# Eight-row sums and the curve's square on GpSimd, box sums in the order 1, 2, 4, 3

**Profile.** One profiled execution on the slowest core, in us unless ns is written; L12 is line 12 of the kernel. 1 busy time (PEld: TensorE's weight loads), 2 busy tenths in 40 slices (PEclk: granted clock), 3 DMA queues, 4 the chain that ended last, 5 costly groups with the idle time before them and its releaser, 6 DMA issues.

```text
span 847.0 us, 12892 instructions; the slowest of 8 cores (840.3 to 847.0 us)
## 1 busy us (share of the span) xinstructions
PE 698.5 (82%) x5393; PEld 673.8 (80%) x5393; DVE 595.4 (70%) x780; ACT 490.6 (58%) x501; POOL 111.2 (13%) x142
## 2 busy tenths in 40 slices
PE   5999779999889999999999889999999999500000
PEld 5999668888789999999999889999999999500000
DVE  0000259777757799999999988999999999887000
ACT  0000110000025899999999969999999999966000
POOL 2000000000000021211211111211212111143500
PEclk9999879999979999999999999999999999855555
DMA  7995004444003368576675856675775846499997
GB/s 194 286 286 181 1 1 149 155 152 152 39 26 73 79 138 162 111 151 140 142 145 113 164 111 125 134 147 120 157 143 118 168 89 112 88 153 183 167 162 128
DMA packets 42490, 113.10 MB, mean 134 GB/s; under 512 B 4768, under 2 KB 21184, under 8 KB 40384
## 3 DMA queue, kind: packets, MB, share of 16 engines
q0 software_dynamic: 16992, 61.87, 41.8%
q1 hardware_dynamic: 25440, 50.41, 19.6%
HBM read 33.63 MB, written 46.14 MB: 94 GB/s over the span
## 4 chain that ended last, share of the span: by engine, by line
PE 77%; issue 6%; ACT 4%; POOL 3%; DMA 2%; DVE 2%; SPq 1%; POOLq 0%; ACTq 0%; DVEq 0%
PE region L432 51%; PE region L404 13%; PE region L348 6%; PE region L442 3%; PE region L349 3%; POOL out L300 2%; DMA big<-in_xw 1%; ACT logs L536 1%; DMA logs<-logs 1%; SPq L240 1%; SPq L243 0%; PE region L378 0%; ACT logs L567 0%; ACT logs L580 0%; ACT logs L588 0%
## 5 line engine op out<-in xcount | busy, mean ns | idle before, releaser
L432 PE MATMUL region<-band,t 128*128 128x128 f32 x4008 | 461.4, 277 | 9.5 <-DVE t L848 9.3
L432 PEld LDWEIGHTS region<-band,t 128*128 128x128 f32 x4008 | 456.6, 193 | 10.2 <-DVE t L848 9.9
L536 ACT ACTIVATE logs<-region,col 128x1024 f32<-128x1024 f32 x64 | 68.9, 1099 | 121.9 <-PE region L432 119.8
L404 PE MATMUL region<-t,logs 128*128 128x256 f32 x488 | 105.5, 379 | 0.0
L404 PEld LDWEIGHTS region<-t,logs 128*128 128x128 f32 x488 | 92.7, 190 | 12.6
L536 ACT ACTIVATE region<-region,col 128x1024 f32<-128x1024 f32 x64 | 69.2, 1084 | 34.4 <-PE region L432 34.4
L348 PE MATMUL region<-big 128*128 128x257 f32 x256 | 79.0, 390 | 9.0 <-DMA big<-in_xw 9.0
L310 POOL DMA_DIRECT2D logs<-logs x31 | 27.0, 869 | 244.4 <-ACT logs L553 215.6
L809 DVE CUSTOM_DVE_ANT_0 big<-region,t 128x512 f32<-128x512 f32 x61 | 42.1, 690 | 22.3 <-PE region L404 22.3
L349 PEld LDWEIGHTS region<-big 128*128 128x128 f32 x256 | 49.4, 193 | 7.7
L889 DVE TENSOR_TENSOR logs<-logs 128x1024 f32<-128x1024 f32 x32 | 39.1, 1223 | 22.8 <-ACT logs L588 22.8
(11 more groups left out here) (175 smaller groups left out, 891.6 us busy)
## 6 DMA issues: line engine op xcount, KB each, us to landing
logs<-logs POOLq DMA_DIRECT2D x62, 512.0 KB, 5.4
logs<-in_xc SPq DMA_DIRECT2D x16, 1024.0 KB, 4.8
out<-big SPq DMA_DIRECT2D x32, 512.0 KB, 6.3
big<-in_xw SPq DMA_DIRECT2D x15, 1024.0 KB, 14.2
out<-logs POOLq DMA_DIRECT2D x28, 512.0 KB, 8.8
out<-big POOLq DMA_DIRECT2D x28, 512.0 KB, 26.5
big<-in_xw SPq DMA_DIRECT2D x1, 768.0 KB, 7.6
big<-in_xw SPq DMA_DIRECT2D x1, 256.0 KB, 3.3
```

The costliest lines, as they stand in the source:

```text
L404: ins = t.matmul(by_row[:, :, r, :], xt[:, n % XT_RING, at + r, jh, :], weights[:, jh, :], start=(jh == 0), stop=(jh == 1))
L432: ins = t.matmul(dst[:, j * W:(j + 1) * W], part, band[:, k, :], start=(part is parts[0]), stop=(part is parts[-1]))
L536: a.activation(dst[:, :], src[:, :], ACT.Ln, bias=col[:, EPSR:EPSR + 1]).then_inc(logged[k], 1)
```

**Starting point.**

- median of 3 runs (range): 850.72 us (848.47 to 850.87)
- the profiled execution, its span: 848.74 us, 847.0 us
- PE busy: 698.5 us (82%)
- DVE busy: 595.4 us (70%)
- ACT busy: 490.6 us (58%)
- POOL busy: 111.2 us (13%)
- chain that ended last, by engine: PE 77%, issue 6%, ACT 4%, POOL 3%

**Reference program.**

```python
x = (x - xmin) / (xmax - xmin + EPS)
measures = jnp.stack([_box_sum(x, k) for k in (2, 4, 8, 16)], axis=-1)
log_r = jnp.log(jnp.asarray(SCALES, jnp.float32))
log_m = jnp.log(measures + EPS)
lr_c = log_r - log_r.mean()
alphas = jnp.einsum('bhwcs,s->bhwc', log_m, lr_c) / jnp.sum(lr_c ** 2)
...
ols_est = alphas[..., None] * log_r
a = log_m - log_m.mean(axis=-1, keepdims=True)
b = ols_est - ols_est.mean(axis=-1, keepdims=True)
sim = (a * b).sum(-1) / (norm(a) * norm(b) + EPS)
alpha_norm = (alphas - moving_mean) / jnp.sqrt(moving_var + BN_EPS) * gamma + beta
x = x * excite[:, None, None, :]
return sim * sigmoid(alpha_norm) + (1.0 - sim) * x
```

**Change tried.**

- VectorE keeps only two blocks of four-row sums (`t4`) instead of four. A new buffer `t8` holds two blocks of eight-row sums, made by GpSimd from `t4` (the first two blocks by VectorE). Box 3 is then 8 matmuls and box 4 is 16.
- TensorE's order in a unit is box 1, box 2, box 4, box 3, transposes.
- Two of VectorE's six combining passes write PSUM in place of SBUF, so that each of the six has one operand in PSUM. Region `third_ps` is held until the last of them, `fourth` until the fifth.
- The curve is squared on GpSimd in every unit, as a plain product; before it was on VectorE in even and on ScalarE in odd units. The scales of the other two squares and an epsilon are adapted.
- ScalarE's order is logarithms 1, 2, the rest's square, logarithms 4, 3, then the first step of the inverse, then `offset`.

```diff
-LINEAR_SCALE = 1.0 / math.sqrt(20.0)
-CURVE_SCALE = 1.0 / math.sqrt(6.0)
-REST_SCALE = 1.0 / math.sqrt(30.0)
+LINEAR_SCALE = math.sqrt(6.0 / 20.0)
+REST_SCALE = math.sqrt(6.0 / 30.0)
+ROOT_EPS = 6.0 * EPS
 TINY = 1e-37
...
-        t4 = sb("t4", [W, FOURS * ROWS, CH])
+        t4 = sb("t4", [W, 2 * ROWS, CH])
+        t8 = sb("t8", [W, 2 * ROWS, CH])
...
+        def eight_row(r):
+
+            return t8[:, r % (2 * ROWS), :]
...
+            def eights(u):
+
+                for f, b, k in blocks_for(u):
+                    if b == CHUNKS:
+                        continue
+                    before = units_before_ring(f, b)
+                    if before:
+                        pool.wait_ge(boxed[2], before)
+                    pool.wait_ge(t4_ready, k + 1)
+                    a = ROWS * (b % 2)
+                    if a:
+                        g.tensor_tensor(t8[:, a:a + ROWS, :], t4[:, a:a + ROWS, :], t4[:, a - 4:a + ROWS - 4, :], ALU.add
+                                        ).then_inc(t8_ready[1], 1)
+                        continue
+                    if b == 0:
+                        g.tensor_copy(t8[:, 0:4, :], t4[:, 0:4, :]).then_inc(pool_own, pool_rows.one())
+                    else:
+                        g.tensor_tensor(t8[:, 0:4, :], t4[:, 0:4, :], t4[:, 2 * ROWS - 4:2 * ROWS, :], ALU.add
+                                        ).then_inc(pool_own, pool_rows.one())
+                    g.tensor_tensor(t8[:, 4:ROWS, :], t4[:, 4:ROWS, :], t4[:, 0:4, :], ALU.add).then_inc(t8_ready[1], 1)
+
+            def square_curve(u):
+
+                pool.wait_ge(curve_ready, u + 1)
+                q = quad[u % QUAD_RING]
+                g.tensor_tensor(q, q, q, ALU.mult).then_inc(curve_squared, 1)
...
                     second_part(y)
+                if u + 1 < UNITS:
+                    eights(u + 1)
                 if v >= 0:
                     whole_norm(v)
+                square_curve(u)
...
-            def box(u, k, dst, rows=range(ROWS)):
+            def box(u, k, dst):
 
                 f, n = of(u)
-                for j in rows:
+                for j in range(ROWS):
                     r = n * ROWS + j
                     if k == 0:
                         parts = [t2[:, (r + 1) % (2 * ROWS), :]]
+                    elif k == 1:
+                        parts = [four_row(f, r + 2)]
+                    elif k == 2:
+                        parts = [eight_row(r + 4)] if r + 4 < H else [four_row(f, q) for q in (r + 4, r) if q < H + PAST]
+                    elif r + 8 < H:
+                        parts = [eight_row(r + 8), eight_row(r)]
                     else:
-                        lags = ((2,), (4, 0), (8, 4, 0, -4))[k - 1]
-                        parts = [four_row(f, r + lag) for lag in lags if 0 <= r + lag < H + PAST]
+                        parts = [four_row(f, q) for q in (r + 8, r + 4) if q < H + PAST] + [eight_row(r)]
                     for part in parts:
                         ins = t.matmul(dst[:, j * W:(j + 1) * W], part, band[:, k, :],
                                        start=(part is parts[0]), stop=(part is parts[-1]))
-                if rows[-1] == ROWS - 1:
-                    ins.then_inc(boxed[k], 1)
+                ins.then_inc(boxed[k], 1)
 
             def turn(u):
 
@@ -452,26 +496,24 @@
                 if u:
                     pe.wait_ge(logged[1], u)
                 box(u, 1, second)
-                if n == 0:
-                    turn(u)
+                pe.wait_ge(t8_ready[0], 2)
                 if u:
-                    pe.wait_ge(d02_ready, u)
+                    pe.wait_ge(t8_ready[1], f * CHUNKS + min(n + 2, CHUNKS) - 2)
+                    pe.wait_ge(lin_ready, u)
+                box(u, 3, fourth)
+                if u:
+                    pe.wait_ge(rest_ready, u)
                 box(u, 2, third_ps)
-                if u:
-                    pe.wait_ge(d30_ready, u)
-                box(u, 3, fourth, range(ROWS // 2))
-                if n:
-                    turn(u)
-                box(u, 3, fourth, range(ROWS // 2, ROWS))
+                turn(u)
...
-                if 0 <= v < UNITS and v % 2:
-                    square_curve(v)
                 if u < UNITS:
                     log(u, 1)
                 if 0 <= v < UNITS:
                     square_rest(v)
                 if u < UNITS:
-                    offset(u)
+                    log(u, 3)
                     log(u, 2)
-                    log(u, 3)
                 if u == UNITS:
                     act.wait_ge(gate_arg, 1)
                     a.activation(gate[:, 4:6], gate[:, 2:4], ACT.Exp).then_inc(gate_exp, 1)
@@ -620,6 +654,8 @@
                 for k in range(4):
                     if w >= 0:
                         invert(w, k)
+                    if k == 0 and u < UNITS:
+                        offset(u)
...
+                    if b < CHUNKS:
+                        before = units_before_ring(f, b)
+                        if before:
+                            dve.wait_ge(boxed[1], before)
+                        if f and b == 1:
+                            dve.wait_ge(boxed[2], before)
+                        if f * CHUNKS + b - (b == 1) > 2:
+                            dve.wait_ge(t8_ready[1], f * CHUNKS + b - (b == 1) - 2)
+                    elif f:
+                        dve.wait_ge(boxed[2], f * CHUNKS)
...
                     done(d.tensor_tensor(third, third_ps[:, :], third, ALU.subtract))
                     d21 = own.now()
                     dve.wait_ge(logged[0], u + 1)
+                    dve.wait_ge(dve_done, d21)
+                    d.tensor_tensor(third_ps[:, :], q, third_ps[:, :], ALU.subtract).then_inc(d02_ready, 1)
+                    dve.wait_ge(logged[3], u + 1)
+                    d.tensor_tensor(fourth[:, :], fourth[:, :], q, ALU.subtract).then_inc(d30_ready, 1)
+                    dve.wait_ge(d02_ready, u + 1)
+                    dve.wait_ge(d30_ready, u + 1)
+                    d.scalar_tensor_tensor(q, third, 2.0, third_ps[:, :], ALU.mult, ALU.add).then_inc(curve_ready, 1)
+                    if tail:
+                        dve.wait_ge(product_ready, y + 1)
+                    d.scalar_tensor_tensor(li, fourth[:, :], 3.0, third, ALU.mult, ALU.add, accum_out=slope[:, u:u + 1]
+                                           ).then_inc(lin_ready, 1)
+                    if u == UNITS - 1:
+                        gate_sums()
                     if u >= NORM_RING:
                         dve.wait_ge(p_summed[u % NORM_RING], 16 * (u // NORM_RING))
-                    d.tensor_tensor(no, q, third_ps[:, :], ALU.subtract).then_inc(d02_ready, 1)
-                    dve.wait_ge(logged[3], u + 1)
-                    if tail:
-                        dve.wait_ge(product_ready, y + 1)
-                    d.tensor_tensor(li, fourth[:, :], q, ALU.subtract).then_inc(d30_ready, 1)
-                    dve.wait_ge(dve_done, d21)
-                    dve.wait_ge(d02_ready, u + 1)
-                    dve.wait_ge(d30_ready, u + 1)
-                    d.scalar_tensor_tensor(q, third, 2.0, no, ALU.mult, ALU.add).then_inc(curve_ready, 1)
-                    d.scalar_tensor_tensor(li, li, 3.0, third, ALU.mult, ALU.add, accum_out=slope[:, u:u + 1]
-                                           ).then_inc(lin_ready, 1)
-                    dve.wait_ge(curve_ready, u + 1)
                     dve.wait_ge(lin_ready, u + 1)
-                    d.scalar_tensor_tensor(no, no, 5.0, li, ALU.mult, ALU.add).then_inc(rest_ready, 1)
-                if now and u % 2 == 0:
-                    d.scalar_tensor_tensor(q, q, CURVE_SCALE ** 2, q, ALU.mult, ALU.mult).then_inc(curve_squared[0], 1)
+                    d.scalar_tensor_tensor(no, third_ps[:, :], 5.0, li, ALU.mult, ALU.add).then_inc(rest_ready, 1)
                 if u == UNITS - 1:
-                    gate_sums()
```

More of the change, by code:

```diff
@@ L26 @@
 EARLY = 3
-FOURS = 4
 PAST = 3
@@ L132, in mk_conv_preact @@
         iv = sb("iv", [128, 2])
-        cst = sb("cst", [128, 4])
-        C_EPS, C_TINY, C_GN = range(3)
+        cst = sb("cst", [128, 2])
+        C_EPS, C_GN = range(2)
         gate = sb("gate", [128, 8])
@@ L153, in mk_conv_preact @@
         t2_ready, t4_ready = sem("t2_ready"), sem("t4_ready")
+        t8_ready = [sem("t8_first_ready"), sem("t8_ready")]
         boxed = [sem(f"boxed{k}") for k in range(4)]
@@ L159, in mk_conv_preact @@
         rest_ready = sem("rest_ready")
-        curve_squared = [sem("curve_squared_by_dve"), sem("curve_squared_by_act")]
+        curve_squared = sem("curve_squared")
         rest_squared = sem("rest_squared")
@@ L172, in mk_conv_preact @@
         out_stored = sem("out_stored")
+        pool_own = sem("pool_own")
         late_ready, late_stored = sem("late_ready"), sem("late_stored")
@@ L209, in four_row, with units_before_ring, first_fours @@
         def four_row(f, r):
[L211 to L219, removed]
```

(73 more changed lines are left out.)

**Estimate beforehand.** It took VectorE to set the pace: 0.61 us of square off and at least 0.14 us of wait on make some 0.45 us a unit less, 32 x 0.45 = 14 us, so 836 us, between 823 and 862.

**Effect.** The edit saved 3.3% of the run time.

The changed kernel takes 821.9 us (median of 4 runs, 819.83 to 823.92) against 850.39 us before; the ratio is 0.967, with a 95% interval of 0.964 to 0.970. In some executions of some kernels here the cores of one die run at a lower clock and take some 3% longer; every time given is from the others.

What follows compares the result with a forecast made beforehand.

Steps and rivals of the forecast that it cites:

- the 5.4 us a unit: On TensorE, keeping 40 of 64 box matmuls removes 5.4 us a unit, said not to be the gain.
- VectorE's term: On VectorE, the square removed and a wait added leave some 0.45 us a unit less, 14 us over 32 units.
- 0.61 us of square: On VectorE, the curve's square of 1.22 us leaves every second unit, 0.61 us a unit.
- one wait of 0.14 us: On VectorE, the pass that overwrites PSUM must wait for the one before it, at least 0.14 us more.
- GpSimd off the path: GpSimd's two new passes a unit run under VectorE's passes and add nothing; it is busy only 15.7 us in 100.
- The strongest way to slower: TensorE gets less clock or GpSimd stretches VectorE's passes; one microsecond lost a unit gives 868 us; chance of slower 0.28.
- a slack of 1 to 2 us: Behind boxes 4 and 3: 24 matmuls, 5.4 us, and a logarithm fit under six VectorE passes, about 7 us.
- The lower clock: TensorE, idle for a third of each unit, is granted less clock, which would eat the 1 to 2 us of slack.

**Why the prediction missed.**

**What paces the kernel.** The forecast of 836 us, 14 us less than before, between 823 and 862, took VectorE as the engine that sets the pace of a unit (8 rows by 128 channels, 32 of them) already, and so counted only what left VectorE; of the 5.4 us a unit that it saw leave TensorE it said that they are not the gain. This step failed, and the measured 821.9 us lies below the range. TensorE set the pace: before, it was busy for 138.0 us in a stretch of 138, at 15.19 us a unit, and VectorE for 131.4, with waits for ScalarE of 0.48 us a unit. The main cause of the gain is the cut in box matmuls, from 64 to 40 a unit. Made alone in the old kernel (half of the matmuls of boxes 3 and 4, the rows left out missing from the sums) it took 821.4 us, as much as the whole change with its 821.9. VectorE's own path, which became the bound, is 14.71 us a unit in that run, and ScalarE is nearly as full; the 0.48 us between the two paces was not in the forecast's sum. The old trace had shown it: TensorE was busy for 100.00 us of 100, beside VectorE with 91.2, and the work of 15.19 us a unit was its own, without a gap. That the forecast had the right direction is in part luck: the term that it stood on could not have made the old kernel faster, which waited for TensorE.

**VectorE's term.** The forecast took 0.61 us of square off VectorE and put one wait of 0.14 us on, some 0.45 us a unit in all. The run with the matmul cut alone has 14.71 us a unit and the changed kernel 14.40, so the term was 0.31 us. Both parts were mis-sized. The square was counted with its length of 1.22 us, but passes that need not wait for each other start 1.13 to 1.14 us apart (549.91, 551.04 and 552.17 us in the old trace): with the square put back on VectorE and ScalarE, units of the changed kernel take 14.34 and 15.41 us in turn, 0.47 us more on average and not 0.61. The wait is a little dearer: the second combining pass starts 363.75 - 362.44 = 1.31 us after the first in the changed kernel, and 1.13 us after it before, so 0.18 us and not 0.14. 0.47 less 0.18 is 0.29, close to the 0.31.

**What the rest of the change costs.** The changed kernel with the square put back took 832.5 and 833.7 us, some 11 us more than with the square on GpSimd, and some 12 us more than the old kernel with nothing but matmuls taken away (821.4 us). The new order, the PSUM destinations and the eight-row sums on GpSimd together thus cost about what moving the square earns. The forecast had only the wait of 0.14 us for them. No run parts them further.

**The starts of the halves.** The units do the first 128 channels and then the second, and each half has a start; the forecast's sum had nothing of its own for them. 14.5 of the 27.2 us between the two profiled spans lie in the first three intervals between units (9.4 us) and in the four where the second half begins (5.1 us). In the first three VectorE and ScalarE have little to do (in the 21 us from 244 on VectorE is busy for 10.7 and TensorE for all of them), and the matmuls count: the first interval fell from 18.94 to 13.14 us, and in the run with only the matmuls cut to 12.69. Where the second half begins that run gains as much as the whole change, 4.9 us.

**GpSimd off the path.** This held, but the reason given, that GpSimd has idle time enough, is not enough. A VectorE pass with two SBUF operands and a GpSimd pass wait for each other. The square on GpSimd with the old passes, where the last two combining passes read SBUF twice, stretched the last one from 1.22 to 2.72 us and made the old kernel slower, 858.4 us; with the matmuls cut as well it took 847.3 us, not 821.4. The changed kernel is spared because each of its six passes under GpSimd's work has an operand in PSUM. With one of its two PSUM destinations moved back to SBUF the last pass took 1.81 us and the kernel 838.0 us. So the PSUM operands are what lets GpSimd take the square; with one of them gone the kernel is slower than the 832.5 and 833.7 us that it takes with the square left where it was.

**The strongest way to slower.** The forecast named a lower clock for TensorE and stretched passes of VectorE as dangers, against a slack of 1 to 2 us behind boxes 4 and 3. Its own terms (about 7 us for six passes, less 5.4 us of matmuls and a logarithm of 1.1 us) leave only some 0.5 us. The changed kernel has 1.37 us: the last logarithm ends at 375.46 us and VectorE's next first pass starts at 376.83, as box 4 already starts beside the last combining pass and not behind it.

The lower clock came true in small. The clock falls to its lower level once in most units. Over boxes 1 and 2 (5.22 us for 3.81) this costs nothing, as TensorE then waits less before boxes 4 and 3. In three units of the second half on the slowest core it comes over boxes 4 and 3 (7.22 us for 5.60), which is more than the slack; ScalarE and then VectorE run late, and the twelve steady units take 14.84 us each and not 14.40: 5.3 us that the change did not get. Three of the eight cores take 14.5 us there. This is also why VectorE's 0.31 us a unit do not show in the total against the run with only the matmuls cut, along with slower units at the two ends: 42.0 us for 39.7 from the first to the fourth, where TensorE's boxes 4 and 3 wait for VectorE's linear pass of the unit before (1.34 us in the trace), and 28.4 us for 26.3 from the 30th to the 32nd.

Eight matmuls of constants put into TensorE's wait for ScalarE raised the granted clock of a stretch in the first half from 0.93 to 0.98, but the falls that were left came over boxes 4 and 3 in 8 units, and the kernel took 829.5 us. What decides when the clock falls is open.

**What to carry to other kernels.**

Take the pace of a unit from each engine's own path before summing what a change removes: the gain of unloading the one that is always busy ends at the next path, here 15.19 to 14.71 us, and what is taken off the next one counts only after that. How long an engine waits for others in a unit (VectorE 0.48 us before) says how far that next path is. Look apart at the units in which a pipeline fills; they may be bound by one engine alone. Before a pass goes to GpSimd, see which VectorE passes will run beside it: those with two SBUF operands will wait for it, and it for them, and one operand in PSUM avoids that. Count also what the rearrangement itself costs, here about as much as the moved pass earned. A mean granted clock says little: where in the unit the lower level comes decides what it costs.

**What the runs showed of the hardware.**

- A GpSimd `tensor_tensor` of 128x1024 f32 takes 2.37 us with two different input slices (the eight-row sums) and 1.88 us where both inputs are the same tile (the square), beside passes of VectorE with an operand in PSUM, which stay at 1.22 to 1.23 us. A VectorE pass that writes its result to PSUM takes 1.23 us, one that writes to SBUF 1.21.
- A VectorE pass of 1.22 us with two SBUF operands, issued during a GpSimd pass that reads SBUF, ended 1.08 us after that pass in the three kernels where it happened; its length was 1.81 us or 2.72 us, by how much of the GpSimd pass was left.
- VectorE passes of 1.22 us that need not wait for each other start 1.13 to 1.14 us apart; one that overwrites or reads what the pass before it works on starts 1.31 to 1.35 us after it.
- TensorE's granted clock was 0.53 over 3.5 us in a unit in which TensorE had waited twice, for 2.47 and 2.12 us, and 0.54 over 3.4 us in one in which it had waited 1.34 and 2.27 us. Eight matmuls a unit in place of most of the first wait raised the mean over 138 us from 0.93 to 0.98 and did not keep the clock up.
